# State tiles of 8 states by 16 channel rows in place of 16 states by 8 rows, in a fused state-space mixer and mixture-of-experts block

### Which function is being tuned?

```python
x = x + ssm(layernorm(x));  x = x + moe(layernorm(x))
# ssm, per head: xz = x @ W_in; xin, z = halves of it
xc  = silu(causal_conv4(xin));  dtr, B, C = split(xc @ W_xp)      # 1, 16, 16
dt  = softplus(dtr * W_dt + b_dt);  A = -exp(A_log)               # A: channel x state
h_t = exp(dt_t * A) * h_{t-1} + dt_t * B_t * xc_t                 # 256 channels x 16 states
y_t = sum_n h_t[:, n] * C_t[n] + Dp * xc_t;  out = (y * silu(z)) @ W_out
# moe: top 2 of 8 experts, 128 -> 256 -> 128, relu, gates by softmax over the two
```

### What was edited?

A tile now holds 8 states of 16 channel rows. A fetched set of 16 rows (again 512 KB in SBUF) serves two tiles, 8 slots apart: one for each half of the states. Of its two decays the first goes to a new buffer of four, the second in place. B and C come in halves of 8 states: both halves of C are copied to SBUF, and B is projected three times a chunk (half 0 for tiles 0-7, half 1 for 8-23, half 0 again for 24-31), in banks that change, so that stage a of the next chunk uses one bank and then the other. All tables of slots are new, and the selection matrices, the B and C weights and `A_log` are laid out for the new tiles.

```diff
-AHEAD = 8
+SETS = 8
+DECAYS = 4
+NN = 8
+ROWS = P // NN
-def channel(i):
-    return i // DT, i % DT // NS, i % NS
+def tile(i):
+    k = i % SETS
+    return i // (2 * SETS), i // SETS in (1, 2), 2 * (k % NS) + k // NS
+def first_use(i):
+    return i // SETS % 2 == 0
...
-PE_AT = dict(turn=3, in0=4, in1=5, in2=6, in3=9, dtr=11, dt0=11, dt1=17, c=18, b=27, y=4, out=5, turn2=9,
-             route=10)
+PE_AT = dict(turn=2, in0=2, in1=4, in2=5, in3=7, dtr=13, dt0=13, dt1=15, c0=19, c1=19, b0=22, b1=5, b2=21,
+             y=0, out=3, turn2=6, route=9)
...
+        def b_bank(par, i):
+            return ps_ab[par] if i // SETS in (0, 3) else ps_ab[1 - par]
...
-                sp.dma_start(rows[:, i % AHEAD, :, :], spread[par, T, r:r + H, :, :].partition_broadcast(N)
-                             ).then_inc(s_ld[i % AHEAD], 16)
+                source = spread[par, T, ROWS * u:ROWS * u + ROWS, :, :].unsqueeze(1)
+                sp.dma_start(rows[:, i % SETS, :, :], source.to_broadcast([ROWS, NN, 2, TOK])
+                             ).then_inc(s_ld[i % SETS], 16)
...
-                    if cb is not None and i + AHEAD < DI:
-                        fetch(cb, i + AHEAD, 1 - par)
+                    if cb is not None and not first_use(i) and i + SETS < DI:
+                        fetch(cb, i + SETS, 1 - par)
...
+                if first_use(i):
+                    nonneg(act, s_h, n + 1 - (DECAYS if k >= DECAYS else SETS + DECAYS))
+                    to = decay[:, k % DECAYS, :]
+                else:
+                    act.wait_ge(s_de, n - SETS + 1)
+                    to = rows[:, k, 0, :]
+                act.activation(to, rows[:, k, 0, :], ACT.Exp, scale=neg_a[:, i:i + 1]).then_inc(s_de, 1)
...
+                if i == PE_AT["b0"]:
+                    pe.wait_ge(s_cv, 2 * c + 2)
+                    nonneg(pe, s_dr, DI * (c - 1) + 3 * SETS)
+                    project([wbc2[:, 0, T, 0, :] for T in range(NT)], xcs, ps_ab[par], s_b)
+            def stage_b(c, i, par, ahead):
+                xcs = [xc[:, par, T, :] for T in range(NT)]
+                if i == PE_AT["b1"]:
+                    nonneg(pe, s_dr, DI * c)
+                    if ahead:
+                        pe.wait_ge(s_cv, 2 * c + 4)
+                    project([wbc2[:, 0, T, 1, :] for T in range(NT)], xcs, ps_ab[1 - par], s_b)
+                if i == PE_AT["b2"]:
+                    pe.wait_ge(s_dr, DI * c + SETS)
+                    if ahead:
+                        pe.wait_ge(s_c, 2 * c + 4)
+                    project([wbc2[:, 0, T, 0, :] for T in range(NT)], xcs, ps_ab[par], s_b)
...
-                if i == 0:
-                    dve.wait_ge(s_b, c + 1)
+                for k, at in enumerate((0, SETS, 3 * SETS)):
+                    if i == at:
+                        dve.wait_ge(s_b, 3 * c + k + 1)
```

More of the change, by code:

```diff
@@ L70 @@
[L70 to L82, removed]
@@ new lines @@
+ACT_AT = dict(norm=0, xnT=1, cv0=2, cv1=6, z0=9, silu=11, dtr=11, sp00=12, sp01=12, sp02=14, sp10=16, sp11=17,
+              sp12=17, c0=19, c1=20, norm2=7, turn2=11, expo=14)
+DVE_AT = dict(stat0=0, stat1=1, stat2=1, dt0=32, dt1=37, gate0=42, gate1=5, x2=11, cstat0=11, cstat1=12,
+              cstat2=13)
+POOL_AT = dict(rstd=0, mul0=13, mul1=19, rstd2=3)
+SP_AT = dict(xt=3, store=11, residual=0, spread00=16, spread10=15, spread01=16, spread11=18)
+ROUTE_AT = [24, 26, 26, 28, 28, 28, 28, 28, 28, 28, 28, 28, 28, 28, 28, 28, 28]
@@ new lines @@
+HIDDEN_AT = [13, 14, 14, 14, 14, 14, 15, 16, 19, 21, 22, 22, 25, 26, 30, 31]
+RELU_AT = [12, 14, 15, 15, 15, 15, 15, 18, 21, 22, 22, 23, 25, 30, 30, 31]
+EXPERT_AT = [14, 14, 14, 14, 17, 17, 20, 20, 22, 23, 26, 26, 31, 31, 33, 33]
+SCALE_AT = [15, 15, 19, 21, 25, 30, 31, 34]
+ADD_AT = [12, 19, 20, 23, 28, 33, 35, 44]
+HIDDEN_LAST = [9, 14, 14, 14, 14, 14, 14, 14, 16, 17, 18, 21, 21, 22, 23, 24]
+RELU_LAST = [12, 15, 15, 15, 16, 16, 17, 20, 20, 20, 22, 25, 27, 28, 28, 28]
+EXPERT_LAST = [14, 14, 14, 14, 14, 15, 17, 20, 21, 21, 23, 23, 23, 26, 30, 32]
@@ L96 @@
+SCALE_LAST = [15, 16, 20, 21, 27, 28, 33, 35]
+ADD_LAST = [13, 16, 22, 23, 25, 27, 33, 45]
 Y_AT = 6
 K_ID, K_YSEL = 0, 128
-K_HM1 = K_YSEL + NQ * 32
+K_HM1 = K_YSEL + 2 * 32
 K_HM2 = K_HM1 + H
@@ L149, in build @@
         wtap = sb("wtap", [P, TAPS, NT * DT * H])
-        wbc = sb("wbc", [P, 2, NT, N, H])
+        wbc = sb("wbc", [P, 2, NT, 2, P // (H * NN), H, NN])
         wdtr = sb("wdtr", [P, NT, 32])
@@ L169, in build @@
         sz = sb("sz", [P, 2, NT, TOK])
-        cmat = sb("cmat", [P, 2, TOK])
+        cmat = sb("cmat", [P, 2, 2, TOK])
         soft = sb("soft", [P, TOK])
         val = sb("val", [P, 2, NT, TOK])
-        rows = sb("rows", [P, AHEAD, 2, TOK])
+        rows = sb("rows", [P, SETS, 2, TOK])
+        decay = sb("decay", [P, DECAYS, TOK])
         spread = nc.dram_tensor("spread", [2, NT, P, 2, TOK], F32, kind="Internal").ap()
@@ L210, in build @@
         ident = cst[:, K_ID:K_ID + P]
-        ysel = cst[:, K_YSEL:K_YSEL + NQ * 32].rearrange("p (q m) -> p q m", q=NQ)
+        ysel = cst[:, K_YSEL:K_YSEL + 2 * 32].rearrange("p (q m) -> p q m", q=2)
         head_of_in = cst[:, K_HM1:K_HM1 + H]
@@ L241, in build @@
         s_wr = [[sem(f"spread_{w}{T}") for T in range(NT)] for w in range(2)]
-        s_ld = [sem(f"rows_{r}") for r in range(AHEAD)]
+        s_ld = [sem(f"rows_{r}") for r in range(SETS)]
         s_de = sem("decay_ready")
@@ L270, in build @@
         R_STEPS = 17
+        JOBS = 10
         SMALL = 6
@@ L308, in fetched @@
         def fetched(c, i):
-            return 16 * (DI // AHEAD * c + i // AHEAD + 1)
+            return 16 * (NT * c + i // (2 * SETS) + 1)
+        def b_bank(par, i):
+            return ps_ab[par] if i // SETS in (0, 3) else ps_ab[1 - par]
         def nonneg(eng, s, value):
@@ L345, in fetch @@
             def fetch(c, i, par):
-                T, q, s = channel(i)
-                r = H * (NQ * s + q)
+                T, _, u = tile(i)
                 n = DI * c + i
-                if i % DT == 0:
+                if i % (2 * SETS) == 0:
                     if not isinstance(c, int):
-                        sp.compute_val(n - AHEAD + 1)
+                        sp.compute_val(n - SETS + 1)
                     for w in range(2):
                         sp.wait_ge(s_wr[w][T], 16 * (c + 1))
-                nonneg(sp, s_h, n - AHEAD + 1)
-                sp.dma_start(rows[:, i % AHEAD, :, :], spread[par, T, r:r + H, :, :].partition_broadcast(N)
-                             ).then_inc(s_ld[i % AHEAD], 16)
+                nonneg(sp, s_h, n - SETS + 1)
+                source = spread[par, T, ROWS * u:ROWS * u + ROWS, :, :].unsqueeze(1)
+                sp.dma_start(rows[:, i % SETS, :, :], source.to_broadcast([ROWS, NN, 2, TOK])
+                             ).then_inc(s_ld[i % SETS], 16)
             def step(ca, cb, cc, cd, par):
@@ L365, in step @@
                                     spread_out(ca, w, T, par)
-                    if cb is not None and i + AHEAD < DI:
-                        fetch(cb, i + AHEAD, 1 - par)
-                    if ca is not None and i + AHEAD >= DI:
-                        fetch(ca, i + AHEAD - DI, par)
+                    if cb is not None and not first_use(i) and i + SETS < DI:
+                        fetch(cb, i + SETS, 1 - par)
+                    if ca is not None and i + SETS >= DI:
+                        fetch(ca, i + SETS - DI, par)
                     if i == SP_AT["store"] and cd is not None:
@@ L397, in product @@
                 if i == 0:
-                    pool.wait_ge(s_c, c + 1)
-                pool.tensor_tensor(prod[:, n_mod(i), :], state[:, n_mod(i), :], cmat[:, par, :],
+                    pool.wait_ge(s_c, 2 * c + 2)
+                pool.tensor_tensor(prod[:, n_mod(i), :], state[:, n_mod(i), :], cmat[:, par, tile(i)[1], :],
                                    ALU.mult).then_inc(s_pr, 1)
@@ L461, in decays, with a_copy @@
             def decays(c, i):
-                T, q, s = channel(i)
-                d = DT * T + NQ * s + q
+                k = i % SETS
+                n = DI * c + i
                 if isinstance(c, int) and c == 0 and i == 0:
                     act.wait_ge(s_aneg, 1)
[L466 to L472, removed]
+                act.wait_ge(s_ld[k], fetched(c, i))
+                if first_use(i):
[5 more added lines that the diff above has]
+                act.activation(to, rows[:, k, 0, :], ACT.Exp, scale=neg_a[:, i:i + 1]).then_inc(s_de, 1)
+            def a_copy(dst, job, c, bank, done):
+                act.wait_ge(s_ta, JOBS * c + job + 1)
+                act.activation(dst, bank[:, :], ACT.Copy).then_inc(done, 1)
             def normalize(src, r, sh, dst, done):
@@ L480, in conv_out @@
             def conv_out(c, T, par):
-                act.wait_ge(s_ta, 9 * c + 1 + T + 1)
+                act.wait_ge(s_ta, JOBS * c + 1 + T + 1)
```

(86 more changed lines are left out.)

20 lines of the change are left out of this document (5 added, 15 removed).

### What does the profiler show before the change?

How to read it: one execution, slowest core, us unless ns; L and a number is a source line. 1 busy time by engine, 2 the same in 40 slices (tenths; PEclk the granted TensorE clock), 3 DMA queues, 4 the chain that set the end, 5 groups by cost and what they waited for, 6 DMA issues and landing times. The chain is left out here.

```text
span 703.9 us, 9394 instructions
## 1 busy us (share of the span) xinstructions
PE 560.0 (80%) x2448; PEld 272.9 (39%) x2448; DVE 534.5 (76%) x883; ACT 444.3 (63%) x870; POOL 443.8 (63%) x404
## 2 busy tenths in 40 slices
PE   1654654199999889989968989898998895899697
PEld 0212111043554345435542545243543452355364
DVE  3018778989999997999588989789798979886300
ACT  2434643458787867787557867686768775376254
POOL 0016456556897688768666879477875887578123
PEclk9966857598999899999989999889999998699799
DMA  6059999999999999999999999999999999792000
GB/s 203 0 138 242 235 245 253 253 250 249 275 287 268 217 259 281 264 223 254 258 231 229 224 257 250 238 244 251 251 242 249 257 267 283 217 231 61 15 1 16
DMA packets 56888, 152.50 MB, mean 217 GB/s; under 512 B 5806, under 2 KB 19270, under 8 KB 56838
## 3 DMA queue, kind: packets, MB, share of 16 engines
q1 hardware_dynamic: 56838, 151.96, 88.0%
HBM read 141.46 MB, written 10.49 MB: 216 GB/s over the span
## 5 line engine op out<-in xcount | busy, mean ns | idle before, releaser
L399 POOL TENSOR_TENSOR prod<-state,cmat 128x512 f32<-128x512 f32 x256 | 322.8, 1275 | 130.0 <-DVE state L763 100.0
L467 ACT ACTIVATE rows<-rows,neg_a 128x512 f32<-128x512 f32 x256 | 178.6, 720 | 94.5 <-DMA rows<-spread 87.9
L744 DVE TENSOR_TENSOR ps_dr<-rows,ps_ab 128x512 f32<-128x512 f32 x256 | 173.7, 679 | 29.5 <-DMA rows<-spread 13.0
L763 DVE TENSOR_TENSOR_SCAN state<-rows,carry,ps_dr 128x512 f32<-128x512 f32 x128 | 162.7, 1272 | 9.1 <-ACT rows L467 7.7
L763 DVE TENSOR_TENSOR_SCAN state<-rows,ps_dr 128x512 f32<-128x512 f32 x128 | 155.0, 1211 | 12.6 <-ACT rows L467 11.5
L656 PE MATMUL ps_c<-xn2T,w 128*128 128x512 f32 x224 | 129.4, 662 | 16.6 <-ACT hid L503 16.5
L675 PEld LDWEIGHTS ps_c<-w,hid 128*128 128x128 f32 x896 | 113.4, 194 | 36.1 <-issue 36.1
L675 PE MATMUL ps_c<-w,hid 128*128 128x128 f32 x896 | 124.3, 284 | 0.0
L503 ACT ACTIVATE hid<-ps_c,b 128x512 f32<-128x512 f32 x112 | 77.0, 688 | 50.0 <-PE ps_c L656 49.7
L598 PE MATMUL ps_y<-prod,cst 128*32 128x512 f32 x512 | 79.0, 693 | 7.3 <-POOL prod L399 7.3
L442 POOL TENSOR_TENSOR acc<-scaled,acc 128x512 f32<-128x512 f32 x56 | 71.3, 1273 | 19.1 <-ACT scaled L513 17.2
(11 more groups left out here) (102 smaller groups left out, 485.2 us busy)
## 6 DMA issues: line engine op xcount, KB each, us to landing
rows<-spread SPq DMA_DIRECT2D x256, 512.0 KB, 10.0
spread<-val SPq DMA_DIRECT2D x32, 256.0 KB, 9.7
xt<-x_in SPq DMA_DIRECT2D x8, 256.0 KB, 6.2
xres<-x_in SPq DMA_DIRECT2D x8, 256.0 KB, 9.3
block_out<-acc SPq DMA_DIRECT2D x8, 256.0 KB, 2.4
w<-w_in SPq DMA_DIRECT2D x1, 1024.0 KB
cw_b<-conv_w_in SPq DMA_DIRECT2D x1, 512.0 KB, 4.0
cst<-consts_in SPq DMA_DIRECT2D x1, 158.0 KB, 2.6
```

The lines of the kernel that those rows point to most:

```text
L399: pool.tensor_tensor(prod[:, n_mod(i), :], state[:, n_mod(i), :], cmat[:, par, :], ALU.mult).then_inc(s_pr, 1)
L467: act.activation(rows[:, i % AHEAD, 0, :], rows[:, i % AHEAD, 0, :], ACT.Exp, scale=neg_a[:, d:d + 1]).then_inc(s_de, 1)
L744: dve.tensor_tensor(ps_dr[i % DRB][:, :], rows[:, i % AHEAD, 1, :], ps_ab[par][:, :], ALU.mult).then_inc(s_dr, 1)
L763: dve.tensor_tensor_scan(state[:, n_mod(i), :], rows[:, i % AHEAD, 0, :], ps_dr[i % DRB][:, :], initial, ALU.mult, ALU.add).then_inc(s_h, 1)
```

### What were the times without the change?

| | |
|---|---|
| median of 3 runs | 700.14 us (695.83 to 712.05) |
| profiled execution, its own time | 705.66 us |
| its span | 703.9 us |
| TensorE, busy | 560.0 us (80%) |
| VectorE, busy | 534.5 us (76%) |
| ScalarE, busy | 444.3 us (63%) |
| GpSimd, busy | 443.8 us (63%) |
| moved by DMA | 152.50 MB, mean 217 GB/s |

### Did it help?

New time over old: 1.0551, so slower.

| | before | after |
|---|---|---|
| median | 704.94 us (695.83 to 712.05, 4 runs) | 738.7 us (736.77 to 741.37, 4 runs) |
| ratio | | 1.0551, 95% interval 1.0496 to 1.0607 |
| span of the profiled run | 703.9 us | 739.6 us |
| TensorE busy | 560.0 us | 597.4 us |
| VectorE busy | 534.5 us | 538.8 us |

The account below looks back on a forecast made before the run. The prediction took DMA transfers as the bound; with fetches halved, a chunk takes about 69.5 us in place of 74, eight chunks save 36 us, 700 - 36 = 664, stated as 662 us, 8 times in 10 between 638 and 690.

Parts of the forecast that it names:

- The transfers set the pace before: DMA, busy all the time at about 250 GB/s, sets 74 us a chunk; halved fetches need some 42 us.
- TensorE's added 6.7 us a chunk would hide: Three more projections on TensorE add 6.7 us, 73 by busy time; its need is taken as 66 to 69 us.
- TensorE at 92% before: TensorE's busy share in three windows of the kernel before, read as some 66 to 68 us a chunk.
- The exchange of banks costs 1 to 3 us a chunk: Two banks change hands four times a chunk; VectorE waits for B at the eighth and 24th tile, 1 to 3 us.
- The way to the other side: TensorE's added 6.7 us all real, plus bank waits: 75 us a chunk, 706 us; chance within 2% 0.15, slower 0.07.

### Why was the prediction wrong?

The forecast was 662 us, 638 to 690, and the kernel took 738.7 us against 704.9 us before. It got slower mainly because the three added projections, 12 instructions of TensorE a chunk, cost 35 to 48 us of time, and did not hide; the shared fetches gained only 28 us. The exchange of banks and the new slots cost the rest, 14 us with the full work.

- **The transfers set the pace before: right.** With one fetch for two tiles and nothing else of the change, the kernel took 676.9 us, 28 us less than before (ratio 0.965). A chunk went from 74.0 to 70.8 us. The forecast had 69.5 us for the whole change.
- **TensorE's added 6.7 us a chunk would hide: wrong, and the main cause.** The price was nearly right (with the three projections added TensorE's busy time rose by 47.0 us in all, 5.9 us a chunk). But the prediction, which came to 73 us a chunk by busy time, then took TensorE's need as only 66 to 69 us, since the end of a matmul lies under the next. No run shows such a reserve. With the fetches shared and this work added (the projections and one copy on ScalarE), and no bank changing hands, the kernel took 724.5 us: 47.5 us more, as much as TensorE's busy time grew. Spread over the chunk in place of packed at its end it took 724.7 us. From the other end, the kernel after with these projections cut to 32 columns, and ScalarE's copies kept, took 704.1 us, 35 us less. Once the transfers no longer set the pace TensorE is busy for 380 of 410 us, and its instructions run in one order: what is added delays the matmuls behind it, dt, C, B and the experts, for which ScalarE and then VectorE wait. Whether the work is put in first or taken out last, its 48 or 35 us are more than the gain of 28 us.
- **TensorE at 92% before: read too high.** That was the share of three windows, which are the busiest. From 130 to 540 us TensorE was busy for 361 of 410 us, 88%, some 65 us of a chunk of 74. With the work added to the shared fetches it was busy for 372 of 410 us, some 71 us of a chunk (both are estimates from these shares), and yet the chunk took 78.0 us. The 7 us between them are idle time of TensorE, which the prediction let the added work fill.
- **The exchange of banks costs 1 to 3 us a chunk: mis-sized in part.** VectorE's wait for B at tiles 8 and 24 is about 2.3 and 3.1 us, over 5 us a chunk. With all the work and slots of the change and each chunk in its own bank the kernel took 714.6 us, so the exchange costs at most 24 us in all, 3 us a chunk net: the top of the forecast's range. In that kernel two late projections (3.5 us) are missing and the granted clock is higher (0.932 in place of 0.911 in the profiled runs), so the exchange itself may be cheaper. The quarters of eight tiles that end in an exchange were 23.2 and 24.9 us long, and 19.6 and 19.5 us without it.
- **The new slots** were not in the forecast. Without the exchange the kernel took 714.6 us with them and 724.7 us with those of before, so with the full work they are no loss. What they cost without it no run shows alone.
- **The way to the other side had the mechanism**: all of TensorE's work real and waits on the banks, at 75 us a chunk and 706 us, no faster. The chunk was 81.0 us, and the kernel slower.

Put together in one order: 705 before, 28 less for the fetches, 48 more for TensorE's and ScalarE's added work, 10 less for the slots, 24 more for the exchange. That is 739 us, and 738.7 were measured. The parts come from medians of two sets of runs, in which the kernel before took 705.2 and 703.5 us, and they are not shares of their own: another order gives others. The work costs 48 us when it is added to the shared fetches and 35 us when it is taken out of the whole change. The slots and the exchange together cost 14 us with the full work (738.7 against 724.7) and 27 us with the projections cut (704.1 against 676.9). So with these matmuls all but gone the rest of the change still gave back what the fetches gained: 704.1 us, against 703.5 for the kernel before in the same set.

Still open is why the idle time of TensorE (30 to 50 of 410 us) stays in every one of these kernels. An order of work made for the added matmuls may hide part of them: with the slots of the change the added work came to 38 us over the shared fetches, with those of before to 48, but the granted clock was higher there too.

### What carries over to other kernels?

Before a transfer is taken off the path, read how far the next engine is from its limit in the same windows, and add to that engine what the change gives it; here TensorE was at 93% (380 of 410 us) with the transfers out of the way, and had no room for 9% more. Read that share over whole rounds and not in the busiest windows. Take the added time of an in-order engine as a cost of the full size unless a run shows it hidden. If a buffer is to serve two users in turn, count what each has to finish by the moment of exchange and not only the wait itself.

### What did the runs show of the hardware?

An operand moved from PSUM to SBUF made two engines slower. With B in PSUM a product of VectorE took 677 ns (128x512 float32) and GpSimd's 1274 ns; with B copied to SBUF, so that both inputs of VectorE's product lay there, they took 880 and 1548 ns on average. It isn't slower in itself: from 300 to 380 us its times (min/median/max) were

```profile
L776 DVE TENSOR_TENSOR ps_dr<-rows,bmat x30: 666/673/1794, 303.2 to 379.8; 128x512 f32<-128x512 f32 x30
```

so at least half ran at the old speed, and some took up to 1.1 us longer, as if they had stood behind one of the other engine's. The timeline shows this both ways:

```profile
305.03 0.67 DVE L776 TENSOR_TENSOR ps_dr<-rows,bmat 128x512 f32<-128x512 f32 x1
305.18 1.63 POOL L413 TENSOR_TENSOR prod<-state,cmat 128x512 f32<-128x512 f32 x1
...
306.77 1.27 POOL L456 TENSOR_TENSOR acc<-scaled,acc 128x512 f32<-128x512 f32 x1
307.38 1.22 DVE L776 TENSOR_TENSOR ps_dr<-rows,bmat 128x512 f32<-128x512 f32 x1
```

VectorE's product at 307.38 began while GpSimd had 0.66 us to go, and took 0.55 us longer than the one at 305.03. GpSimd's product at 305.18 began while VectorE's had 0.52 us to go, and took 0.36 us longer than its mean with B in PSUM. The Trainium skill, SBUF — State Buffer, section "SBUF: two separate sides", says that a VectorE operation with two SBUF inputs and a GpSimd operation that reads SBUF contend for a shared pair of ports: whichever starts first has it for the whole instruction, and the other fully blocks. The trace agrees: the one that began second took longer, each time by no more than the first had left, and the longest drive took 1794 ns beside the 673 ns of the median. In all VectorE was busy 592.8 us in place of 538.8, GpSimd 540.7 in place of 442.6.
